# A matmul of the selection's counts, half a step later in TensorE's program

## The chip, the cores and the metric

The kernel runs on one core of a Trainium2 chip. The metric is device time in microseconds (us) of one execution, median of the runs shown. Engines are called by the names of the profile: PE is TensorE, PEld its weight loads, DVE VectorE, ACT ScalarE, POOL GpSimd, SP SyncE.

## The reference, cut to what matters

The input is 32 images of 256 channels and 64 x 64 pixels, float32. One layer does this to each image:

```python
x = x + conv(_ln_c(x))              # norm over channels, pooled squeeze-excite, max of two affine branches
t = to_tokens(x)                    # 4096 tokens of 256
z = _ln_t(t)
weights = z @ wr + br               # one router weight per token
sel_idx = top_k(weights, 2048)[:2047]
h = gelu(z[sel_idx] @ w1 + b1)      # 256 -> 1024
y = (h @ w2 + b2) * weights[sel_idx]
z = z.at[sel_idx].set(z[sel_idx] + y)   # (processed + z)
x = from_tokens(t + z)
```

The selection of the 2047 heaviest tokens has to be exact. The kernel finds the threshold digit by digit: the weights become sortable 32-bit keys, and in each of eight rounds fifteen candidate digits are tried at once by counting how many keys reach each.

## The kernel before, in words

Five images are in work at a time. One *period* does the feed-forward network (FFN) of image b, the last piece of b-1, the selection of b+1, the convolution branch and second norm of b+2, and the loading and first norm of b+3. The middle 28 periods have the same program: one is unrolled, and 27 run as nine turns of a hardware loop of three periods each (`run`). The first of a turn is called the *head* below.

A period has 32 *steps*. In step s PE runs `first_product` (6 matmuls, L580, the hidden layer of 128 units for 512 tokens), then the jobs of slot 2s, then `second_product` of the step two back (8 matmuls, L595; every eighth time two more on L593 ahead of its halves, which bring in the bias), then the jobs of slot 2s+1. L593 waits on `s_y`: DVE must have read the bank's former content in `add_rows` (L922, four instructions onto `y_out`, of which the second and the fourth count up `s_y`).

`plan` (its constants are in `AT`) places all other work, the jobs, in slots of half a step for each engine. Each engine runs its own program in that order, and semaphores alone keep them together; nothing waits for a slot as such. DVE and ACT have no product of their own in a step but ACT's Gelu (L672), and so run ahead of PE or behind it, as their waits let them. Jobs that matter here:

- TK, round r = 0..7 of the selection. DVE reads the counts of the round before from a PSUM bank (L744, L746), compares the keys with fifteen candidates (L861) and adds them up for each partition (L866, `count`, which counts up `s_cnt`). PE waits for `s_cnt`, and one small matmul with ones (L553) sums over partitions; it counts up `s_tot`, for which the next round's L744 waits.
- RANK1: the last digit and two masks on DVE (L869, L870), then two matmuls (L559, L560), then ranks on DVE.
- XT, CV, N2: transposes on PE (L455), with ACT and DVE reading the banks. NORM: 64 small matmuls (L494). SE1 to SE4: the squeeze-excite, back and forth between PE, ACT and DVE.
- ZS: DVE's scaling of tokens (L800).

TK, NORM, XT, CV, N2 and RANK1 share three PSUM banks in turn (`bank_uses`, `bank_of`), in the order in which PE comes to them. A job waits until the use three before it has been read.

With PE's place at t + 0.5 and the rounding to half steps, the eight L553 stand in PE's program in slots 3, 6, 9, 11, 14, 17, 20 and 23 of a period, and DVE's half of the rounds in slots 2, 5, 8, 10, 13, 16, 19 and 22. `add_rows` of the image before stands on DVE right behind round 0's `count`, and the bias matmuls L593 stand on PE in step 2, the step behind slot 3.

Of the kernel before, what the change touches and what calls it, by code (L numbers as in the profile page):

```python
# [31 lines left out]
def plan(chunks, fchunks, steps):  # L32

    slots = {e: [[] for _ in range(2 * steps)] for e in ("SP", "POOL", "PE", "ACT", "DVE")}

    def put(stage, k, **at):
        for engine, step in at.items():
            periods, slot = divmod(int(round(2 * step)), 2 * steps)
            slots[engine][slot].append((stage, -periods, k))

    hb = steps // fchunks
    for f in range(fchunks):
        t = hb * f
        put("RL", f, SP=t - 4 if f == 0 else t - 5)
        put("XN", f, ACT=t - 2.5)
        put("XT", f, PE=t - 1.5, ACT=t - 1.5, DVE=t - 1)
        put("FS", f, POOL=t + hb + 2.5)
    for k in range(chunks):
        t = AT["CV"] + AT["CVd"] * k
        put("LX", k, SP=AT["LX"] + AT["CVd"] * k)  # L50
        put("CV", k, PE=t, ACT=t, DVE=t + 0.5)
    for k in range(chunks):
        t = AT["N2"] + AT["CVd"] * k
        put("N2", k, PE=t, ACT=t, DVE=t + 0.5)
    put("LF", 0, PE=AT["N2"] + AT["CVd"] * chunks - 1)
    for i in range(4):
        put("N2M", i, DVE=AT["N2M"] + 0.5 * i)
    for r in range(8):
        t = AT["TK"] + AT["TKd"] * r
        put("TK", r, DVE=t, PE=t + 0.5)  # L60
    put("RANK1", 0, DVE=AT["RANK"], PE=AT["RANK"] + 0.5)
    for i in range(2):
        put("RANK2", i, DVE=AT["RANK"] + 1 + 0.5 * i)
    for k in range(chunks):
        t = AT["ZS"] + AT["ZSd"] * k
        put("ZS", k, DVE=t)
        put("DO", k, SP=t + 2)
        put("SC", k, POOL=AT["SC"] + AT["SCd"] * k)
    for k in range(chunks):
        put("LT", k, SP=AT["LT"] + AT["LTd"] * k)  # L70
        put("N1", k, DVE=AT["N1"] + AT["N1d"] * k)
    for i in range(2):
        put("N1M", i, DVE=AT["N1M"] + 0.5 * i)
    for k in range(chunks):
        t = AT["NORM"] + AT["NORMd"] * k
        put("NORM", k, ACT=t)
    put("NORM", 0, PE=AT["SUM"])
    put("SUM", 0, DVE=AT["SUM"] + 0.5, PE=AT["SUM"] + 0.5)
    t = AT["SE"]
    put("SE1", 0, DVE=t, PE=t + 0.5, ACT=t + 0.5)  # L80
    put("SE2", 0, DVE=t + 1, PE=t + 1.5)
    put("SE3", 0, DVE=t + 2, ACT=t + 2)
    put("SE4", 0, DVE=t + 2.5)
    return slots
# [14 lines left out]
def metaformer_kernel(nc, x, x_tokens, conv_w1, conv_b1, conv_w2, conv_b2, router_w, router_b, ffn_w1, ffn_b1,  # L99
# [19 lines left out]
    AHEAD = max(FULL)  # L119
    assert IMAGES > 2 * AHEAD  # L120
    PLAN = plan(CHUNKS, FCHUNKS, STEPS)

    xT = x.rearrange("b (h p) t -> b p h t", p=P)
# [879 lines left out]
```

## Time and profile before

| | |
|---|---|
| median of 3 runs | 4564.66 us (4562.96 to 4564.93) |
| the profiled execution | 4561.23 us, span of its instructions 4559.4 us |
| PE busy | 4349.3 us, 95% |
| DVE busy | 2980.2 us, 65% |
| ACT busy | 2273.6 us, 50% |
| POOL busy | 1566.1 us, 34% |
| mean granted clock of PE | 0.984 |

In the chain that ended last PE has 81%, DVE 9%, ACT 6%. Busy shares are averages: where PE is at 95%, its remaining idle time is the first thing to look for, and for each piece of it the instruction that ended it.

### The profile page before, as it was taken

To read this page: it belongs to the slowest core of one execution; us is meant where nothing else is said; L and a number is where in the kernel's file an instruction comes from. 1 tells how busy PE (TensorE), PEld (TensorE's weight loads), DVE (VectorE), ACT (ScalarE), POOL (GpSimd) and SP (SyncE) were. 2 spreads that over 40 slices of the span, in tenths; PEclk is the share of its full clock that TensorE was granted. 3 is DMA by queue.
4 is the path that set the end of the run, shared out by engine and by line. 5 is a ranking of instruction groups with operands and counts; after the bars stand their busy time and mean duration, and the time that the engine had idled before them with its cause. 6 is when DMAs were issued, how large, how long until landed. Compare 5 with 4: busy or idle time off the path is not lost.

```text
span 4559.4 us, 84082 instructions
## 1 busy us (share of the span) xinstructions
PE 4349.3 (95%) x27204; PEld 3622.5 (79%) x27204; DVE 2980.2 (65%) x8881; ACT 2273.6 (50%) x4162; POOL 1566.1 (34%) x1541
## 2 busy tenths in 40 slices
PE   3499999999999999999999999999999999999999
PEld 2388888878878887888888788878878888888887
DVE  5866766667666666666667667667667666667531
ACT  3445555445545455555455555445555455555432
POOL 0233233333234332234333234332234332234341
PEclk8699999999999999999999999999999999999999
DMA  4444444344434444444444344444334444344321
GB/s 136 135 154 159 132 133 135 121 158 160 133 118 135 135 158 154 132 131 130 135 158 158 120 133 135 136 159 152 132 124 131 143 158 146 130 134 135 99 93 38
DMA packets 436400, 615.43 MB, mean 135 GB/s; under 512 B 42705, under 2 KB 314771, under 8 KB 435885
## 3 DMA queue, kind: packets, MB, share of 16 engines
q1 hardware_dynamic: 362156, 473.69, 32.9%
q0 software_dynamic: 73728, 135.56, 8.2%
q8 instruction: 239, 3.92, 0.4%
q14 instruction: 277, 2.26, 0.2%
HBM read 339.41 MB, written 337.64 MB: 148 GB/s over the span
## 4 chain that ended last, share of the span: by engine, by line
PE 81%; DVE 9%; ACT 6%; issue 3%; DMA 0%; SPq 0%; DVEq 0%; POOL 0%; ACTq 0%; POOLq 0%
PE psum L595 34%; PE psum L580 28%; PE psum L455 11%; PE psum L544 3%; ACT T L634 3%; PE psum L494 3%; PE psum L593 1%; ACT un L658 1%; DVE above L861 1%; DVE count L866 1%; DVE T L800 1%; DVE xs_lo L909 1%; ACT g L672 1%; DVE y_out L922 1%; ACT xs_hi L665 1%
## 5 line engine op out<-in xcount | busy, mean ns | idle before, releaser
L595 PE MATMUL psum<-w,g 128*128 128x256 f32 x8192 | 1982.9, 382 | 0.0
L595 PEld LDWEIGHTS psum<-w,g 128*128 128x128 f32 x8192 | 1531.0, 190 | 259.7 <-issue 36.2
L672 ACT ACTIVATE g<-psum,fb 128x512 f32<-128x512 f32 x1024 | 704.2, 688 | 1556.8 <-PE psum L580 1556.8
L422 POOL DMA_INDIRECT x_table<-T,index x1024 | 1017.7, 994 | 888.6 <-issue 866.2
L434 POOL DMA_INDIRECT out<-y_out,row_id x512 | 547.2, 1069 | 2101.5 <-DVE y_out L922 1952.7
L580 PE MATMUL psum<-xs_hi,w_hi 128*128 128x512 f32 x2048 | 958.6, 468 | 4.6 <-issue 2.7
L580 PE MATMUL psum<-xs_hi,w_lo 128*128 128x512 f32 x2048 | 811.3, 396 | 0.0
L580 PE MATMUL psum<-xs_lo,w_hi 128*128 128x512 f32 x2048 | 810.5, 396 | 0.0
L782 DVE BATCH_NORM_STATS2 stats<-T 128x6 f32<-128x256 f32 x1024 | 360.5, 413 | 282.9 <-ACT T L625 280.0
L634 ACT ACTIVATE T<-T,offset,rstd 128x256 f32<-128x256 f32 x1024 | 528.1, 592 | 0.0
L825 DVE SCALAR_TENSOR_TENSOR branch<-psum,coef,branch 128x512 f32<-128x512 f32 x512 | 365.2, 748 | 243.6 <-ACT branch L651 243.1
L580 PEld LDWEIGHTS psum<-xs_hi,w_hi 128*128 128x128 f32 x2048 | 387.8, 189 | 97.8 <-issue 24.0
L580 PEld LDWEIGHTS psum<-xs_lo,w_hi 128*128 128x128 f32 x2048 | 386.4, 189 | 93.6
L651 ACT ACTIVATE branch<-psum,coef 128x512 f32<-128x512 f32 x512 | 374.6, 776 | 152.6 <-PE psum L455 150.9
L580 PEld LDWEIGHTS psum<-xs_hi,w_lo 128*128 128x128 f32 x2048 | 388.8, 190 | 60.3
L922 DVE SCALAR_TENSOR_TENSOR y_out<-psum,rows 128x256 f32<-128x256 f32 x512 | 220.1, 478 | 323.7 <-PE psum L595 323.6
L625 ACT COPY T<-psum 128x512 f32<-128x512 f32 x512 | 274.5, 586 | 214.5 <-PE psum L455 214.5
L775 DVE BATCH_NORM_STATS2 stats<-T 128x6 f32<-128x256 f32 x1024 | 357.3, 411 | 9.6 <-DMA T<-x_tokens 9.1
L909 DVE TENSOR_TENSOR xs_lo<-psum,xs_hi 128x512 fp32r<-128x512 f32 x256 | 164.9, 686 | 303.7 <-ACT xs_hi L665 303.7
L831 DVE SCALAR_TENSOR_TENSOR X<-branch,coef,X 128x512 f32<-128x512 f32 x512 | 360.3, 745 | 0.0
L800 DVE TENSOR_SCALAR T<-T,z_scale,z_offset 128x256 f32<-128x256 f32 x1024 | 351.9, 407 | 4.1 <-DVE digit_key L767 3.3
L455 PE MATMUL psum<-ident,X 128*128 128x128 f32 x2048 | 281.1, 282 | 51.2 <-DVE X L831 50.7
(117 smaller groups left out, 3532.8 us busy)
## 6 DMA issues: line engine op xcount, KB each, us to landing
T<-x_tokens SPq DMA_DIRECT2D x256, 512.0 KB, 5.5
X<-x SPq DMA_DIRECT2D x256, 512.0 KB, 4.3
out<-T SPq DMA_DIRECT2D x256, 512.0 KB, 3.5
rows<-x_table SPq DMA_DIRECT2D x128, 520.0 KB, 3.5
x_table<-T,index POOLq DMA_INDIRECT x1024
out<-y_out,row_id POOLq DMA_INDIRECT x512, 4.3
T<-ffn_w SPq DMA_DIRECT2D x1, 1024.0 KB, 5.3
w<-ffn_w SPq DMA_DIRECT2D x1, 1024.0 KB, 7.8
```

The lines of the kernel that those rows point to most:

```text
L422: pool.indirect_dma_start(x_table[q], IndirectOffsetOnAxis(ap=index[:, j:j + 1], axis=0), T[q][:, j, :], None, bounds_check=CHOSEN - 1, oo ...
L434: pool.indirect_dma_start(out, IndirectOffsetOnAxis(ap=row_id[r][:, i:i + 1], axis=0), y_out[r][:, i, :], None, bounds_check=ROWS - 1, oob ...
L455: return nc.tensor.matmul(out, src, ident[:], is_transpose=True, skip_group_check=True, **flags)
L580: m = nc.tensor.matmul(bank[:], w[:, half, h * P:(h + 1) * P], v[f % 2][:, half, :], start=(n == 0), stop=(n == 5))
L595: m = nc.tensor.matmul(y_ps[half][:, (i % 2) * C:(i % 2 + 1) * C], g[r][:, tokens(i, P)], w2[:, h, :], start=False, stop=(h == HB - 1), sk ...
L634: a = nc.scalar.activation(row, row, ACT.Identity, bias=offset1[:, j:j + 1], scale=rstd[0][:, j:j + 1])
L651: nc.scalar.activation(branch[h][:], p.bank(job, h)[:], ACT.Identity, bias=coef[:, h, 3:4], scale=coef[:, h, 2:3]).then_inc(s_branch, 1)
L672: nc.scalar.activation(g[g_place(p.q, s)][:], bank[:], ACT.Gelu_apprx_tanh, bias=fb1[:, h:h + 1]).then_inc(s_g, 1)
L782: ins = nc.vector.bn_stats(stats[1][:, j, :], T[q][:, j, 0:C])
L800: ins = nc.vector.tensor_scalar(row, row, z_scale[:, j:j + 1], z_offset[:, j:j + 1], ALU.mult, ALU.add)
L825: nc.vector.scalar_tensor_tensor(branch[h][:], p.bank(job, h)[:], coef[:, h, 0:1], branch[h][:], ALU.mult, ALU.max).then_inc(s_max, 1)
L831: nc.vector.scalar_tensor_tensor(at, branch[h][:], coef[:, h, 1:2], at, ALU.add, ALU.add).then_inc(s_x2, 1)
```

## The change

One line of `plan`. PE's half of a TK job is placed one step behind DVE's, where it was half a step behind:

```diff
     for r in range(8):
         t = AT["TK"] + AT["TKd"] * r
-        put("TK", r, DVE=t, PE=t + 0.5)
+        put("TK", r, DVE=t, PE=t + 1)
     put("RANK1", 0, DVE=AT["RANK"], PE=AT["RANK"] + 0.5)
```

The slots of L553 become 4, 7, 10, 12, 15, 18, 21 and 24. DVE's places and all other jobs stay. In PE's program L553 is moved past:

| round | moved past |
|---|---|
| 0, 2, 5 | one first product |
| 1 | one second product |
| 3 | one first product; it stays ahead of NORM |
| 4 | SE1 and a second product |
| 6 | a second product with its two bias matmuls; it stays behind CV's first chunk |
| 7 | one first product; it was behind N2's first chunk |

The order in which the three banks are used, and so which job waits for which, is the same in both kernels. Nothing is added or removed, and no DMA is issued by PE.

## Rows read from the trace of the kernel before

**Rows 1.** Waits of PE, whole span; columns: us in total, times, longest us.
```profile
PE psum L553 <- DVE count L866: 74.8, 67, 8.6
```
**Rows 2.** Waits of PE in three stretches: 0:230, 230:369 and 1740:1878.
```profile
PE psum L553 <- DVE count L866: 19.5, 6, 8.6
...
PE psum L553 <- DVE count L866: 3.0, 2, 2.4
...
PE psum L553 <- DVE count L866: 3.4, 2, 2.8
```
**Rows 3.** Waits of DVE, whole span.
```profile
DVE tmp L751 <- issue: 23.5, 8, 3.1
```
**Rows 4.** Timeline of PE, 2009 to 2026: start us, us, instruction, [idle before].
```profile
2009.32 1.89 PE L595 MATMUL psum<-w,g 128*128 128x256 f32 x8
...
2011.28 0.40 PE L580 MATMUL psum<-xs_hi,w_lo 128*128 128x512 f32 x1
...
2012.22 0.39 PE L580 MATMUL psum<-xs_lo,w_hi 128*128 128x512 f32 x1
2012.45 1.89 PE L595 MATMUL psum<-w,g 128*128 128x256 f32 x8
...
2023.20 1.89 PE L595 MATMUL psum<-w,g 128*128 128x256 f32 x8
...
2025.27 0.39 PE L580 MATMUL psum<-xs_hi,w_lo 128*128 128x512 f32 x1
```
**Rows 5.** Timeline of all engines, 2013 to 2017, around round 0's matmul.
```profile
2013.96 0.66 DVE L866 TENSOR_REDUCE count<-above 128x15 bf16<-128x480 bf16 x1
...
2014.60 1.65 DVE L922 SCALAR_TENSOR_TENSOR y_out<-psum,rows 128x256 f32<-128x256 f32 x4
...
2014.76 0.18 PE L553 MATMUL psum<-count,ones_b 128*128 128x15 bf16 x1 [0.42 <-DVE count L866]
...
2015.20 0.39 PE L580 MATMUL psum<-xs_hi,w_lo 128*128 128x512 f32 x1
...
2016.36 0.40 PE L593 MATMUL psum<-b_pair,ones_r 128*128 128x512 f32 x1
```
**Rows 6.** Timeline of all engines, 1743 to 1746, the same place in a head.
```profile
1743.18 1.65 DVE L922 SCALAR_TENSOR_TENSOR y_out<-psum,rows 128x256 f32<-128x256 f32 x4
...
1744.95 0.40 PE L593 MATMUL psum<-b_pair,ones_r 128*128 128x512 f32 x1
```
**Rows 7.** Timeline of PE, 2047 to 2062: round 6's matmul, then RANK1's.
```profile
2048.84 1.03 PE L455 MATMUL psum<-ident,T 128*128 128x128 f32 x8
2050.40 0.17 PE L553 MATMUL psum<-count,ones_b 128*128 128x15 bf16 x1 [0.53 <-DVE count L866]
2050.53 0.49 PE L593 MATMUL psum<-b_pair,ones_r 128*128 128x512 f32 x1
...
2060.72 1.04 PE L455 MATMUL psum<-ident,T 128*128 128x128 f32 x8
2061.59 0.19 PE L559 MATMUL psum<-gt_eq,tri 128*128 128x64 bf16 x1
```
**Rows 8.** Busy us of PE, PEld, DVE, ACT, POOL; clock, DMA share, GB/s.
```profile
913.00:923.60 10.60, 7.57 (x22) 5.73 (x21) 9.10 (x29) 4.46 (x9) 3.40 (x4) 0.68 0.52 170
1739.50:1750.00 10.50, 7.67 (x36) 6.03 (x35) 9.80 (x33) 5.88 (x13) 3.36 (x4) 1.00 0.52 173
...
3383.00:3395.00 12.00, 8.38 (x31) 6.76 (x32) 10.00 (x32) 4.88 (x10) 3.98 (x4) 0.86 0.61 192
```
**Rows 9.** Timeline of all engines, 2030 to 2060: work behind later rounds.
```profile
2030.42 0.66 DVE L866 TENSOR_REDUCE count<-above 128x15 bf16<-128x480 bf16 x1
...
2035.18 1.04 PE L455 MATMUL psum<-ident,un 128*128 128x128 f32 x8
...
2045.93 0.69 ACT L672 ACTIVATE g<-psum,fb 128x512 f32<-128x512 f32 x1 [2.89 <-PE psum L580]
...
2059.06 0.23 DVE L870 TENSOR_SCALAR gt_eq<-low_key,base 128x32 bf16<-128x32 f32 x1
```

## The prediction

> **What bounds the kernel now.** The page comes first: PE is busy 95% of the span, so what PE loses is what the kernel can win back. Next come the waits of PE alone: the largest line is the very instruction that is moved, L553 waiting for DVE's `count`, 74.8 us in 67 waits [rows 1]. The same view by stretches tells where they lie: 19.5 us before 230 us [rows 2], when the first image goes through with no FFN beside it. That leaves 74.8 - 19.5 = 55.3 us in the 31 images with FFN.
>
> I then went through L553 in the timeline, image by image. In the steady state only two of the eight rounds wait. Round 6 waits 0.53 us in each image [rows 7]. Round 0 waits 0.26 to 0.69 us (0.42 in [rows 5]) in 21 of the images 2 to 30, and about 3 us in the eight that follow a jump of the hardware loop (a period with both waits has 3.4 us [rows 2]): there DVE's first instruction of the turn comes 3 us late, eight times, with nothing that it waits for [rows 3]. Image 1 waits 2.4 us [rows 2]. In the other six rounds `count` is done before PE comes.
>
> In five of these images the wait costs more than itself. Around the wait of one head the granted clock is 0.68 over 10.6 us, around that of another 0.86 over 12 us; around the 2.8 us wait before 1743 us it stays 1.00 [rows 2, 8]. These are stretches at half clock (1.2 of 2.4 GHz). There are two like the first and three like the last (with 10 us for image 1), so at most 2 x 10.8 x 0.32 + 34 x 0.14, some 11.7 us, are lost; since PE also idles in them I take 10.
>
> **The change, part by part.** Nothing is computed differently, so the sum is of waits that go, waits that come, and what a moved matmul costs by its neighbours.
>
> *What L553 costs without a wait.* From the start of a second product to the second matmul of the next first product it is 11.28 - 9.32 = 1.96 us without L553 and 25.27 - 23.20 = 2.07 with it [rows 4]: 0.11. Between a first and a second product I saw a little less; no row stands for it, so it lies between 0 and 0.11, and I take 0.05. Four rounds (0, 2, 3, 5) move from the dearer to the cheaper place and three (1, 4, 6) the other way; rounds 0 and 6 are priced with their waits, so the rest gives 0.06 us per image, 30 x 0.06 = 2 us, between 0 and 4.
>
> *Round 0, plain images.* Today the same distance is 15.20 - 12.45 = 2.75 us [rows 4, 5], 0.79 over the plain 1.96. Without L553 there, the first product would be over at 12.45 + (12.22 - 9.32) = 2015.35 for its last matmul's start; the next start follows 0.23 us later [rows 4], plus 0.05 for L553, so L593 could start at 2015.63. `count` ended at 2014.62 and is no hindrance. But L593 needs the first half of `y_out`, which DVE makes behind `count`. Four of these take 1.65 us, starting 0.39 apart at 0.48 each, so the second ends at 2014.60 + 0.87 = 2015.47 and is seen 0.14 later (as `count`'s end at 2014.62 is by L553 at 2014.76): 2015.61 [rows 5]. Today L593 starts at 2016.36, so 0.73 to 0.75 is won, and not more however long the wait was, since `y_out` becomes the next stop.
>
> *Round 0, heads.* The same bound decides. `y_out` starts at 1743.18, so its half is seen at 1743.18 + 1.01 = 1744.19, against L593 at 1744.95 [rows 6]: 0.76 us, although 2.8 us of wait stood there and a first product (1.4 us) now runs under it. The wait does not go, it splits: some 1.5 us at L553 and 0.7 at L593. So 29 images give about 0.73 us each, 21 us (a few plain images with the shortest waits 0.1 less). Image 1 has no `y_out` before it, and there the full first product is covered: 1.4 us.
>
> *Round 6.* The transposes of CV are followed by L593 at 50.53 - 48.84 = 1.69 us; where the same eight transposes meet no wait the next matmul comes at 61.59 - 60.72 = 0.87 [rows 7]. So 0.82 goes; L553 behind the second product costs 0.11: 0.71 x 30 images = 21 us. `count` is done at about 2050.26 and L553 would come near 2052, so no wait is left there. The bound from below is 0.53 - 0.11 = 0.42, 13 us.
>
> *What is late next.* DVE gets its counts up to a half step later. Round 3: the transposes at 2035.18 reuse its bank and need round 4's `count`, over at 2031.08, 4.1 us before; it moves by a first product, 1.4. Round 4: the squeeze-excite on DVE and ACT's tanh follow it; it moves by a second product and itself, under 2 us, and ACT stood idle 2.89 us before the Gelu behind that tanh. Round 7: RANK1's masks end at 2059.29, its matmul comes at 2061.59, 2.3 us later, and it moves by at most 1.4 [rows 7, 9]. The first two keep about 1 us or more. The masks keep 0.9, and 0.2 if PE's gain of 0.7 at round 6 doesn't move DVE along. In the prologue no FFN stands between the slots: nothing moves. The last image I count at nothing.
>
> *The clock.* In heads PE's idle stretch before the bias matmul falls from about 3 to 2.3 us, now cut by L553. Image 1's falls to 1. Half the 10 us come back, I take 5, between -13 (all eight heads fall as the worst does: its 10.6 x 0.32 = 3.4 us, cut like the sum from 11.7 to 10, is 2.9; 8 x 2.9 = 23, less 10) and 10. The Trainium skill, "TensorE: Matmul & The Clock Gate", section "Part 1: The HAM clock gate", says that idling returns the array to half rate and that the observing hardware runs freely, independent of the kernel. By that rule any head may fall whose wait remains, which would make it the clock rival below; the trace agrees in that some heads fell and others didn't.
>
> **Sum.** 2 + 21 + 1.4 + 21 = 45.4 us, and 5 for the clock: 50. The profiled execution took 4561.2 us, so 4511 for it; the median of the runs is 3.4 higher, and on that footing I forecast **4514 us**.
>
> **Rivals.** (1) *Clock*: the waits go as computed but all heads fall to half clock: 45.4 - 13 = 32 us won, 4532. For it: the worst heads already lose that much; against: their idle stretch gets shorter. (2) *Refill*: the counts come later, DVE falls behind, and PE's 45 us return at other stops (the transposes that wait for DVE's X, or RANK1): 4561 to 4565, no change. Against it: DVE is busy 65%, and plain images have 0.2 to 2 us of spare at each stop; for it: round 0 shows how `y_out` takes a wait's place. (3) *RANK1 the other way*: round 7's count behind a first product delays the masks, and L559, ahead of all else on PE, waits in each of 31 images. It decides from 2.3 us of lateness on; at 2 us of wait each, 62 - 45 = 17 us lost, 4582. The rows allow at most 1.4 + 0.7 of lateness, short of the point. (4) *More*: `y_out`'s half is seen earlier than I bound it, the clock comes back in full and no head falls: 45.4 + 10 + 8 x 0.7 = 61, 4504.
>
> **How the numbers follow.** Forecast 0.72, clock 0.08, refill 0.07, RANK1 0.04, more 0.09. The range runs from the fourth rival, 4503, to just over the first, 4534; it leaves out refill and RANK1. A change under 0.2% (9 us) can't be told from none here. Faster: 0.72 + 0.08 + 0.09, 0.89; within: 0.07; slower: 0.04.
>
> **What would show it.** Right: round 6's wait at L553 gone; in plain images no wait at round 0; in heads a wait near 1.5 us at L553 and a new one of about 0.7 at L593, ended by `y_out`; the line of L553 near 19.5 + 8 x 1.5 + 1 = 32 us; round 0's matmuls of one plain image and the next 0.73 + 0.71 + 0.06 = 1.5 us closer; the clock at 1.00 in more of the heads. Wrong: a new line of waits at L559, L455 or L580 that is of the order of 20 us or more, or round 6 still waiting.

## The result, and the profile after

The changed kernel takes 4508.85 us (median of 4 runs, 4507.47 to 4510.53), the kernel before 4564.8 us (4 runs, 4562.96 to 4567.46). The ratio is 0.9878, 95% interval 0.9863 to 0.9893: 1.2% faster. The forecast was 4514, range 4503 to 4534.

The waits of PE over the whole span, after (us in total, times, longest us):

```profile
PE psum L553 <- DVE count L866: 33.3, 15, 8.6
PE psum L455 <- DVE xs_lo L909: 15.8, 30, 0.5
PE psum L593 <- DVE y_out L922: 4.7, 8, 0.6
PE psum L559 <- DVE gt_eq L870: 0.8, 1, 0.8
```

The first line was 74.8 in 67 waits [rows 1]; the prologue has about 19 us of it in both kernels, as the runs below with no wait left in any head show. The third line is new, and all its eight waits stand in the eight heads. The second and the fourth were there before with nearly the same values (15.9 and 1.1 in total).

PE's timeline in a plain image, round 0, after (start us, us, instruction):

```profile
1990.73 1.89 PE L595 MATMUL psum<-w,g 128*128 128x256 f32 x8
1992.26 0.58 PE L580 MATMUL psum<-xs_hi,w_hi 128*128 128x512 f32 x1
...
1993.61 0.40 PE L580 MATMUL psum<-xs_lo,w_hi 128*128 128x512 f32 x1
1993.84 0.18 PE L553 MATMUL psum<-count,ones_b 128*128 128x15 bf16 x1
1993.88 0.48 PE L593 MATMUL psum<-b_pair,ones_r 128*128 128x512 f32 x1
```

From the second product to the bias matmul it is 93.88 - 90.73 = 3.15 us, where it was 16.36 - 12.45 = 3.91 [rows 4, 5]: 0.76 won. No wait is left in this image, and none came: L593 starts 0.04 us behind L553.

In the eight periods right behind a head, and in periods 2 and 3 (periods are counted from 0 here), `y_out` holds L593 for less than the view of waits lists. Period 12, after, all engines:

```profile
1858.77 1.65 DVE L922 SCALAR_TENSOR_TENSOR y_out<-psum,rows 128x256 f32<-128x256 f32 x4
...
1859.53 0.18 PE L553 MATMUL psum<-count,ones_b 128*128 128x15 bf16 x1
...
1859.69 0.50 PE L593 MATMUL psum<-b_pair,ones_r 128*128 128x512 f32 x1
```

L593 comes 0.16 us behind L553 here, and 0.92 behind the start of `y_out`, the same distance as in the heads below.

The same place in a head, after, all engines:

```profile
1724.42 1.65 DVE L922 SCALAR_TENSOR_TENSOR y_out<-psum,rows 128x256 f32<-128x256 f32 x4
...
1724.58 0.18 PE L553 MATMUL psum<-count,ones_b 128*128 128x15 bf16 x1 [1.88 <-DVE count L866]
...
1725.35 0.50 PE L593 MATMUL psum<-b_pair,ones_r 128*128 128x512 f32 x1 [0.59 <-DVE y_out L922]
```

The one wait of 2.8 us has become two, 1.88 and 0.59 us. `y_out` starts at 1724.42 and L593 comes 0.93 later; before it was 1744.95 - 1743.18 = 1.77 [rows 6].

PE's timeline at round 6, after:

```profile
2026.39 1.04 PE L455 MATMUL psum<-ident,T 128*128 128x128 f32 x8
2027.18 0.48 PE L593 MATMUL psum<-b_pair,ones_r 128*128 128x512 f32 x1
...
2028.60 1.02 PE L595 MATMUL psum<-w,g 128*128 128x256 f32 x4
2029.46 0.17 PE L553 MATMUL psum<-count,ones_b 128*128 128x15 bf16 x1
2029.48 0.48 PE L580 MATMUL psum<-xs_hi,w_hi 128*128 128x512 f32 x1
```

L593 follows the transposes by 0.79 us, where it was 1.69 [rows 7], and L553 finds its count ready a second product later.

Busy times and granted clock behind three heads, after (PE, PEld, DVE, ACT, POOL in us, then clock, DMA share, GB/s):

```profile
906.00:917.00 11.00, 8.31 (x31) 6.43 (x30) 8.70 (x27) 4.82 (x10) 3.96 (x4) 0.84 0.57 192
1721.00:1732.00 11.00, 8.54 (x39) 6.78 (x38) 9.69 (x31) 6.58 (x13) 3.97 (x4) 1.00 0.57 192
1313.00:1324.00 11.00, 8.57 (x32) 6.68 (x31) 9.21 (x30) 5.19 (x11) 3.67 (x4) 0.84 0.53 179
```

Two heads of eight still fall to half clock (clock 0.84 over 11 us), each for about half as long as the first of [rows 8]; image 1 no longer does.

**The account by steps.** The rest of this document measures PE step by step: from the second matmul of one first product to that of the next, before less after, added over the periods 0 to 30 of the two profiles. All gains and losses of steps below are worked out so; in the table a loss is negative.

| part of a period | forecast, us | measured, us |
|---|---|---|
| steps 1 to 3: rounds 0 and 1, their waits and the clock behind them | 21 + 1.4 + 5 | 50.25 - 20.59 + 0.41 = 30.1 |
| step 10: round 6 | 21 | 25.1 |
| steps 4 to 9, 11 and 12: the other moved matmuls | 2 | -1.7 |
| the other steps, no moved matmul in them | 0 | -1.4 |
| sum | 50 | 52.1 |

The two spans differ by 50.7, since the prologue was 1.4 us longer in the profile after. The medians differ by 56: the profiled execution of before (4561.2 us) was on the low side of its runs. The last experiment bears on that.

### The profile page after: what moved, and what is told of

It reads as the page before. It is cut to its first block, busy times and chain, and to the rows that moved or that the text cites. A ratio compares the mean times of both kernels' runs of the same rounds, so it can differ in the third digit from the quotient of the medians.

```text
span 4508.7 us, 84082 instructions
## 1 busy us (share of the span) xinstructions
PE 4334.5 (96%) x27204; PEld 3615.4 (80%) x27204; DVE 2979.3 (66%) x8881; ACT 2275.3 (50%) x4162; POOL 1554.4 (34%) x1541
## 4 chain that ended last, share of the span: by engine, by line
PE 91%; DVE 4%; ACT 3%; issue 2%; DMA 0%; SPq 0%; DVEq 0%; POOL 0%; POOLq 0%; ACTq 0%
PE psum L595 39%; PE psum L580 31%; PE psum L455 12%; PE psum L544 3%; PE psum L494 3%; PE psum L593 1%; ACT T L634 1%; PE psum L481 1%; DVE xs_lo L909 1%; PE psum L505 1%; DVE X L831 1%; ACT xs_hi L665 0%; DVE T L800 0%; ACT un L658 0%; PE psum L512 0%
## 5 line engine op out<-in xcount | busy, mean ns | idle before, releaser
L434 POOL DMA_INDIRECT out<-y_out,row_id x512 | 536.5, 1048 | 2083.2 <-DVE y_out L922 1934.3
L580 PE MATMUL psum<-xs_hi,w_hi 128*128 128x512 f32 x2048 | 961.8, 470 | 5.6 <-issue 3.8
L580 PE MATMUL psum<-xs_hi,w_lo 128*128 128x512 f32 x2048 | 810.2, 396 | 0.0
L580 PE MATMUL psum<-xs_lo,w_hi 128*128 128x512 f32 x2048 | 808.6, 395 | 0.0
L580 PEld LDWEIGHTS psum<-xs_hi,w_hi 128*128 128x128 f32 x2048 | 387.0, 189 | 105.3 <-issue 30.9
L580 PEld LDWEIGHTS psum<-xs_lo,w_hi 128*128 128x128 f32 x2048 | 385.5, 188 | 94.1
L580 PEld LDWEIGHTS psum<-xs_hi,w_lo 128*128 128x128 f32 x2048 | 387.9, 189 | 60.6
L455 PE MATMUL psum<-ident,X 128*128 128x128 f32 x2048 | 281.1, 282 | 51.3 <-DVE X L831 50.9
```

Of the source, the lines that this page charges most:

```text
L434: pool.indirect_dma_start(out, IndirectOffsetOnAxis(ap=row_id[r][:, i:i + 1], axis=0), y_out[r][:, i, :], None, bounds_check=ROWS - 1, oob ...
L455: return nc.tensor.matmul(out, src, ident[:], is_transpose=True, skip_group_check=True, **flags)
L580: m = nc.tensor.matmul(bank[:], w[:, half, h * P:(h + 1) * P], v[f % 2][:, half, :], start=(n == 0), stop=(n == 5))
```

## The experiments

Times are medians of five runs unless said; the kernel before, on the same chips, had 4564.0 us (first four kernels) and 4563.2 us (the next four).

### Round 6 alone

```diff
-        put("TK", r, DVE=t, PE=t + 0.5)
+        put("TK", r, DVE=t, PE=t + (1 if r == 6 else 0.5))
```

> Only round 6's matmul is moved half a step later; the other seven stay where they were before. Theory (the waits of rounds 0 and 6 are two separate losses that add up): round 6's wait of 0.53 us at L553 is gone in images 1 to 30, 0.7 us each, 21 us: 4544 us. Round 0 still waits as before, and the half clock behind the heads' waits stays (some 10 us in the trace). Rival (one shared wait: what PE gains at round 6 it gives back at round 0 of the next image, because DVE sets the pace): round 0's waits grow by 0.7 us and the time stays within 5 us of 4565.

Measured: 4540.0 us, ratio 0.9946 (0.9932 to 0.9959), 24 us less where 21 were expected. Step 10 gains 25.8 us over the periods, nearly as in the changed kernel. The waits of PE show that round 0 gave nothing back:

```profile
PE psum L553 <- DVE count L866: 55.7, 36, 8.6
```

It was 74.8 in 67 [rows 1]; 19 us in 31 waits are gone, and round 0's waits are as they were (0.41 and 0.63 us in plain images). The shared wait is refuted. The heads all fell to half clock in this profile, and step 2, which stands behind their waits, lost 3.5 us over the periods.

### Round 0 alone

```diff
-        put("TK", r, DVE=t, PE=t + 0.5)
+        put("TK", r, DVE=t, PE=t + (1 if r == 0 else 0.5))
```

> Only round 0's matmul is moved half a step later. Theory: 0.73 us in 29 images, 1.4 in image 1, and some 7 of the 10 us of half clock come back with the heads' shorter waits: 22 + 7 = 29 us, 4536; in the heads a wait of about 1.7 us at L553 and 0.6 at L593; round 6 still waits 0.53 us in each image. Rival (the clock's return in the changed kernel came from something else than round 0): 22 us, 4543, with the stretches of half clock in the trace as before.

Measured: 4547.56 us, ratio 0.9961 (0.9947 to 0.9975), 16.5 us less. Neither figure was met by the median; the profiled execution, the fastest of the five, took 4542.63, so the account that follows, which goes by it, leaves 5 us of the median open. Steps 1 and 2 do gain as in the changed kernel in plain images (1.03 - 0.27 in one, 0.80 - 0.12 in the next). Against the forecast two things are missing in the trace. Five heads fall to half clock, not two, and step 2 loses 24.7 us where it loses 20.6 in the changed kernel. And step 3, which gains 0.4 us in the changed kernel, loses 3.1. PE's timeline shows that loss in one plain image:

```profile
2007.99 0.40 PE L580 MATMUL psum<-xs_hi,w_lo 128*128 128x512 f32 x1
2008.22 0.39 PE L580 MATMUL psum<-xs_lo,w_hi 128*128 128x512 f32 x1
2008.56 0.18 PE L553 MATMUL psum<-count,ones_b 128*128 128x15 bf16 x1
```

and DVE's, at the same place, the count that this L553 waits for:

```profile
2007.77 0.66 DVE L866 TENSOR_REDUCE count<-above 128x15 bf16<-128x480 bf16 x1
```

The count ends at 2008.43 and L553 starts 0.13 later: round 1 has become the stop. PE comes 0.34 us after the last matmul, where without a wait it is 0.23 (93.84 - 93.61 above), so 0.1 us is lost in this image, and 0.1 to 0.2 in nearly all others but the five heads that fell, where PE comes over 1 us behind the count. The view of waits doesn't list it, being so small: only the distance to the count tells it.

### Rounds 1, 2, 3, 4, 5 and 7, without 0 and 6

```diff
-        put("TK", r, DVE=t, PE=t + 0.5)
+        put("TK", r, DVE=t, PE=t + (0.5 if r in (0, 6) else 1))
```

> Rounds 1, 2, 3, 4, 5 and 7 are moved half a step later, rounds 0 and 6 stay. Theory: no wait stood there, only the matmul's own cost of 0.05 or 0.11 us by its neighbours changes, 2 us or less in all: 4561 to 4566, with the waits of rounds 0 and 6 as before. Rival (later counts make DVE late): new waits of PE, slower by more than 5 us, 4570 or over.

Measured: 4564.39 us (11 runs), ratio 0.9999 (0.9990 to 1.0008). These moves alone change nothing that can be told. In the trace steps 4 to 9, 11 and 12 lose 1.7 us in all.

### Round 0 one more half step later

```diff
-        put("TK", r, DVE=t, PE=t + 1)
+        put("TK", r, DVE=t, PE=t + (1.5 if r == 0 else 1))
```

(against the changed kernel, as the next ones but for rounds 0 and 1)

> As the changed kernel, but round 0's matmul is one more half step later, behind the bias matmuls and the second product of step 2. Theory (in the heads the bias matmul L593 waits for y_out in any case, so L553's own 1.5 to 2 us of wait ahead of it costs nothing beyond that): L553's wait in the heads is gone, L593's grows from 0.6 to over 2 us and starts at the same time after y_out; 4507 to 4512 us. Rival (each wait is a loss of its own): 8 x 1.6 = 13 us less, 4496.

Measured: 4509.84 us, ratio to before 0.9888 (0.9872 to 0.9904), as the changed kernel. PE's waits:

```profile
PE psum L593 <- DVE y_out L922: 20.4, 8, 2.9
...
PE psum L553 <- DVE count L866: 19.5, 6, 8.6
```

No head waits at L553 any more (the six left are the prologue's), and the eight at L593 went from 4.7 to 20.4 us. So in the heads `y_out`'s landing sets PE's time, and L553's wait ahead of it cost nothing of its own. Unforeseen: no head fell to half clock in the profile, whose span is 4504.6 us against 4508.7. Little of these 4 us is shown to be the clock's: 1.4 lie in the prologue, 1.9 in step 31 and 1.2 in steps 1 to 3. The timed runs spread from 4506 to 4521, so their median doesn't show them either.

The same place in period 12, right behind a head, all engines:

```profile
1853.61 1.65 DVE L922 SCALAR_TENSOR_TENSOR y_out<-psum,rows 128x256 f32<-128x256 f32 x4
...
1854.14 0.39 PE L580 MATMUL psum<-xs_lo,w_hi 128*128 128x512 f32 x1
...
1854.53 0.50 PE L593 MATMUL psum<-b_pair,ones_r 128*128 128x512 f32 x1
```

L593 comes 0.92 us behind the start of `y_out`, as in the heads, and 0.39 behind the last matmul ahead of it, 0.16 more than the 0.23 of a matmul that nothing holds. This is so in ten plain periods.

### Rounds 0 and 1

```diff
-        put("TK", r, DVE=t, PE=t + 0.5)
+        put("TK", r, DVE=t, PE=t + (1 if r < 2 else 0.5))
```

> Rounds 0 and 1 alone are moved. In the run with round 0 alone, round 1's matmul came only 0.13 us behind its count in the plain images, and the step that holds it was 3.1 us longer in all than before. Theory (round 1, which had no wait before, must move along, since round 0's gain otherwise stops there): that loss is gone, 3 us better than round 0 alone in the trace, round 1's matmul 1.5 us or more behind its count; steps 1 to 3 together save 26 to 30 us against 22.5. Rival (round 0 and round 1 are independent, the smaller gain of round 0 alone was the clock's): steps 1 to 3 save the same 22 to 23 us, and the distance of round 1 from its count makes no difference to PE.

Measured: 4542.08 us, ratio 0.9953 (0.9940 to 0.9967). PE's timeline at round 1:

```profile
2007.88 1.89 PE L595 MATMUL psum<-w,g 128*128 128x256 f32 x8
2009.61 0.17 PE L553 MATMUL psum<-count,ones_b 128*128 128x15 bf16 x1
2009.64 0.48 PE L580 MATMUL psum<-xs_hi,w_hi 128*128 128x512 f32 x1
```

and DVE's, the count:

```profile
2007.20 0.66 DVE L866 TENSOR_REDUCE count<-above 128x15 bf16<-128x480 bf16 x1
```

The distance is 1.75 us, and step 3 loses 0.1 us where it lost 3.1 with round 0 alone: round 1 has to move along, as the theory said. The sum of steps 1 to 3, however, is 20.9 and not 26 to 30, because seven heads fell to half clock in this profile against five: step 2 loses 29.3 us where it lost 24.7, and the two heads that fell in addition (near 1733 and 3371 us) hold 4.4 of these 4.7. On the clock the expectation failed.

### The rows of the image before ahead of round 0

```diff
 # DVE, in a step
+                    if s == 1 and -1 in p.offsets:
+                        add_rows(*p.image(-1), FCHUNKS - 1)
                     for job in p.jobs("DVE", 2 * s):
                         stage(p, job)
-                    if s % HB == 1 and (0 if s > HB else -1) in p.offsets:
+                    if s > 1 and s % HB == 1 and (0 if s > HB else -1) in p.offsets:
```

with round 0 one more half step later, as above.

> As the run with round 0 one more half step later, and DVE does the rows of the image before (y_out, L922) ahead of round 0's comparison and count instead of behind them. Theory (in the heads the bias matmul L593 waits for y_out, which is held up by round 0's 1.4 us of DVE work): y_out is ready 1.4 us sooner, L593's waits fall from 20 us in eight to about 10, no wait at round 0 appears in plain images (its matmul stands 2 us later than the rows need): 4510 - 10 = 4500 us. Rival (the rows wait for PE themselves, and counts come 1.7 us later): round 0 or round 1 waits on its count in each plain image, 0.3 us or more each, and the time is 4510 or above.

Measured: 4494.02 us, ratio 0.9849 (0.9835 to 0.9862), 16 us better than with round 0 one more half step later alone (4509.84), where 10 were expected; between the two profiled executions it is 12.4.

```profile
PE psum L553 <- DVE count L866: 19.4, 6, 8.8
...
PE psum L593 <- DVE y_out L922: 9.7, 8, 1.5
```

L593's waits fell by 10.7 us, by 1.3 each, as the theory had it, and no wait on a count came. Part of the rest is in step 2 of the plain images, which loses 0.11 us against before where it lost 0.15 or 0.38 in the run without this edit. The larger figure belongs to the ten plain periods in which `y_out` held L593 for 0.16 us. Here `y_out` starts over 2 us ahead of L593 in every plain period, and L593 stands 0.23 behind the matmul ahead of it: that hold is gone. What is left between 12.4 and 16 comes with the median of the runs without this edit, which spread from 4506 to 4521.

### Six periods to a turn

```diff
-            peeled = (N_FULL - 1) % TURN + 1
+            peeled = (N_FULL - 1) % 6 + 1
...
-            with eng.Fori(0, (N_FULL - peeled) // TURN) as i:
-                for k in range(TURN):
-                    b = nc.snap(i * TURN + (b0 + k), ...
+            with eng.Fori(0, (N_FULL - peeled) // 6) as i:
+                for k in range(6):
+                    b = nc.snap(i * 6 + (b0 + k), ...
```

> The changed kernel with six periods to a turn of the hardware loop instead of three: three jumps back instead of eight, nothing else. Theory (the heads' remaining waits come from DVE's late first instruction behind a jump): DVE's 3 us without a releaser at L751 occur three times instead of eight, L593's waits three times; each head and the image behind it cost 3.1 us over two plain images, so 5 x 3.1 = 15 us less: 4494 us. Rival (the lateness comes from the work of every third image, such as a turn of the three buffers): eight or nine waits stay, 4509 us.

Measured: 4488.70 us, ratio 0.9835 (0.9822 to 0.9849), 20 us better than the changed kernel where 15 were expected; step 31, at whose end PE itself jumps back, gains 4 of them, which I had not counted: 0.4 to 1.0 us at each of the five places where there is no longer a jump. DVE's wait at its first instruction behind a jump:

```profile
DVE tmp L751 <- issue: 9.3, 4, 3.1
```

It was 23.5 in eight [rows 3]. Three of the four are near 3 us, at the three jumps back; the fourth, 0.33 us, is where the loop is left. The waits in the heads are an effect of the jump, and go with it.

### Both

Rows first, round 0 later, and six periods to a turn.

> Both of the others together: the rows ahead of round 0's count, round 0 one more half step later, and six periods to a turn. If both theories hold, three heads are left with about 1.2 us of wait each: 4490 us or a little under, the fastest of all. If the rows ahead do nothing: as the six-period turn alone, 4494.

Measured: 4482.93 us (4482.41 to 4483.27), ratio to before 0.9823 (0.9809 to 0.9836). It is the fastest of all, 26 us under the changed kernel and 7 under the forecast. The two edits don't add up (15 and 20 us alone), since both work on the waits of the same heads.

```profile
PE psum L553 <- DVE count L866: 19.2, 6, 8.6
...
PE psum L593 <- DVE y_out L922: 2.3, 3, 1.0
```

### The same kernels once more

The changed kernel, the kernel before and the one with round 0 alone, unaltered, one profile each.

> The changed kernel once more, one look. The profile before this showed two stretches of half clock, both at heads. Theory (which head falls depends on the alignment of one execution, not on the program): another number or other heads, 0 to 5 of eight, while the waits in plain images and in heads are the same. Rival (the program fixes it): the same two heads near 911 and 1318 us.

> The kernel before once more, one look. Its profile showed five stretches of half clock (image 1 and four heads). Theory (alignment of one execution): another number or other heads. Rival (the program fixes it): the same five, near 234, 916, 1329, 2565 and 3388 us.

> Round 0 alone moved, once more, one look. Five stretches of half clock in its profile, and its timed runs were up to 5 us above the profiled one. Theory (alignment): another number than five, up to eight. Rival (the program fixes it): the same five heads near 915, 1324, 2143, 2963 and 3782 us.

Measured: 4509.77, 4566.59 and 4542.63 us. The stretches of half clock from image 1 to the last head were three in place of two, seven in place of five, and six in place of five, in that order, for the most part at the same heads with others added. In the second profile of before:

```profile
1742.00:1752.00 10.00, 9.57 (x44) 7.93 (x45) 7.75 (x24) 6.21 (x12) 4.38 (x4) 1.00 0.85 286
2155.00:2165.00 10.00, 10.00 (x42) 8.09 (x41) 5.48 (x17) 6.95 (x14) 3.96 (x4) 0.86 0.91 313
2565.00:2575.00 10.00, 9.99 (x34) 8.01 (x35) 7.43 (x22) 4.61 (x9) 3.97 (x4) 0.71 0.88 295
2978.00:2988.00 10.00, 10.00 (x34) 7.99 (x35) 7.39 (x22) 4.62 (x9) 3.97 (x4) 0.71 0.88 294
```

The heads near 2155 and 2978 us fell here and not in the first profile. Its span is 5.4 us longer, of which 3.6 lie in step 2 and 1.5 in the prologue. So part of what separates these two executions is which heads fall. The other two pairs don't show it in the span: the changed kernel with three falls is 0.8 us shorter than with two, and round 0 alone has 4540.8 us both times, since gains elsewhere (prologue, step 31) make up for step 2. On the falls neither theory holds in full: their number varies, but not freely.

## Why the prediction was right

*What bounds.* PE's idle time was the thing to read, and L553's line the right one: the two rounds that waited give all of the gain. Round 6 alone brings 25.8 us at its step, and the rounds without 0 and 6 bring nothing.

*Round 0, plain images.* Forecast 0.73 to 0.75, measured 0.74 to 0.77 from second product to bias matmul where PE itself sets the time, and 0.85 in the ten periods where `y_out` does. Some 0.1 of it is lost again: the next first product comes later behind L593 when L553 stands right before that (95.97 - 93.88 = 2.09 us, not 18.37 - 16.36 = 2.01). That PE's own time or `y_out` bounds the gain is borne out, each in its own periods.

*Round 0, heads.* The forecast said that the wait splits, because `y_out` takes over as the stop, some 1.5 us at L553 and 0.7 at L593. Measured: 1.36 to 2.10 and 0.59. The line of L553 was to come to 32 us and came to 33.3. L593 was bounded at 1.01 us behind the start of `y_out`, and it comes 0.92 to 0.93 behind it in all eight heads and in the ten periods above: that half is seen 0.08 us earlier than the forecast took, a piece of the fourth rival. Four heads (1743, 2154, 2976 and 3798 us before) fall to half clock in neither profile; there 0.4 to 1.2 us are won up to L593, 0.75 in the mean, against the forecast 0.76; in steps 1 and 2 as a whole it is 0.64. That `y_out` and not the count decides was argued from two rows; the run with round 0 still later and the one with the rows first show it.

*Round 6.* Forecast 0.71 per image, measured 25.1 / 31 = 0.8. The 0.82 for the wait that goes was a little low (0.90): it was read from transposes followed by L559, and L593 follows them 0.08 sooner. The 0.11 for the matmul's new place was right. The forecast also counted 30 images where 31 have the gain.

*The matmul's own cost.* This term had the wrong sign: 2 us were to be gained, 1.7 are lost. The forecast had 0.05 us for L553 between a first and a second product and 0.11 behind a second product. Step 9, into which round 5 moves, loses 0.14 and step 8, which it leaves, gains 0.11, in each image alike. In step 9 the second product starts 0.05 us later with L553 ahead of it, and the next first product another 0.09. The 0.05 is thus the delay up to the second product's start; the 0.11 went on to the next first product. What L553 delays behind the second product's start was left out of the first figure.

*What is late next.* Nothing new appeared at L559, L455 or L580, as forecast. But one sentence was incomplete: that the other six rounds don't matter because their count is done before PE comes. In the kernel before, yes. Once round 0 is later, round 1 is 0.13 us behind its count, and it is only its own move that keeps 3 us. The change as a whole moved it, so the sum was right for a reason that I had not given.

*The clock.* Half of 10 us were to come back; after, 11 x 0.16 x 2 = 3.5 us at most are lost, so by this estimate some 7 came back. The steps bear it out: the two heads that fell before and not after (2565 and 3388 us) gain 3.0 us each in steps 1 and 2, the four that fell in neither 0.64. The rival that all heads fall did not happen here, though it did in the run with round 6 alone. The Trainium skill, "TensorE: Matmul & The Clock Gate", section "Part 1: The HAM clock gate", has the observing hardware run freely of the kernel. The second profiles fit that, since other numbers of heads fell in the same program with nearly the same sums of waits at L553 (33.3 and 32.4 us in the changed kernel, 74.8 and 73.8 before); they don't prove it, since the waits of single heads differed by up to 0.7 us. The refill and RANK1 did not occur: RANK1's only wait is 0.8 us, in the prologue. Of the 22 plain periods 14 are 1.4 to 1.5 us shorter, where 1.5 was forecast.

Between the two profiles the forecast of 50 us met the measured 50.7, with errors that cancel, which is luck: 4 more from round 6 and 2.7 from steps 1 to 3, most of it the clock's by the estimate above, against 3.7 from the matmul's own cost and 2.8 in the other steps and the prologue. The median came out 5 us below 4514 because I added the same 3.4 us to both executions: the profiled one of before was 3.6 us under its median, that of after 1.7 over.

## What to carry to other kernels

Where an engine at 95% has to wait ahead of a short instruction in the middle of its program, moving that instruction behind work that needs nothing from it is worth the wait, up to the next stop: look up what the instruction behind it waits for, since that caps the gain. Instructions of one chain have to move together, or the one that stays becomes the stop, with waits too small for the view of waits. A wait that recurs in every n-th turn alone may belong to the loop's jump: here six periods to a turn in place of three were worth 20 us, over a third of what the change itself brought.

## What the runs showed of the hardware

DVE's first instruction behind a jump back of the hardware loop came 2.8 to 3.3 us late in every turn, with nothing that the profile shows it waiting for; with three jumps in place of eight it happened three times.

PE's fall to half clock is not told by the length of the wait alone. In the kernel before, heads with 2.9 and 3.4 us of wait fell (near 1330 and 2564 us), and others with 2.8 and 3.4 did not (near 1743 and 2154). With round 0 two half steps later the eight heads wait 2.1 to 2.9 us in one piece at L593 and none fell in its profile; with round 6 alone the heads wait 2.6 to 3.6 us at L553 and all fell; with the six other rounds moved they wait 2.8 to 3.6, and six fell. With round 0 alone they wait 1.3 to 2.1 and then 0.6, and five or six fell; in the changed kernel, with 1.3 to 2.1 and then 0.6 as well, two or three. In the three kernels without a fall (round 0 later, rows first, both) L553 stands behind the second product in step 2. What decides it was not settled.
